# Edge-weighted sums of a graph network: block distances from GpSimd, one product and one sum per batch of lookups, three of eight one-hots on VectorE

**Trace summary.** How to read it: one execution, slowest core, us unless ns; L and a number is a source line. 1 busy time by engine, 2 the same in 40 slices (tenths; PEclk the granted TensorE clock), 3 DMA queues, 4 the chain that set the end, 5 groups by cost and what they waited for, 6 DMA issues and landing times. The chain is left out here.

```text
span 5974.6 us, 102074 instructions
## 1 busy us (share of the span) xinstructions
PE 4556.3 (76%) x29360; PEld 3314.4 (55%) x29704; DVE 3967.1 (66%) x14252; ACT 4092.3 (68%) x7923; POOL 4226.1 (71%) x4225
## 2 busy tenths in 40 slices
PE   5666666667999997886999999699999845555555
PEld 3666665544666655776555555455555534444544
DVE  5777777767888887997544444444444456676666
ACT  3888888767888787997444444444444458888885
POOL 2777777557777776655777777677777757777774
PEclk9888888858999998998999999799999865555556
DMA  4444444215666665873222222222222223333332
GB/s 148 133 132 133 133 133 134 84 50 150 165 167 163 165 162 157 261 223 108 57 59 60 58 60 57 58 60 58 60 58 60 55 69 81 83 83 83 83 83 60
DMA packets 417309, 625.09 MB, mean 105 GB/s; under 512 B 85708, under 2 KB 270646, under 8 KB 416646
## 3 DMA queue, kind: packets, MB, share of 16 engines
q0 software_dynamic: 151296, 339.07, 21.9%
q1 hardware_dynamic: 264326, 277.47, 16.2%
q10 hardware_dynamic: 1152, 2.01, 0.1%
HBM read 535.33 MB, written 82.91 MB: 103 GB/s over the span
## 5 line engine op out<-in xcount | busy, mean ns | idle before, releaser
L1362 POOL DMA_INDIRECT sum_rows<-tab_row,src_idx x1496 | 1450.7, 970 | 495.9 <-issue 453.4
L1428 PE MATMUL sum_pX<-sum_mask,sum_part 128*128 128x512 bf16 x5988 | 1373.1, 381 | 9.4 <-issue 0.7
L1389 ACT ACTIVATE sum_hot<-iota,local 128x128 f32<-128x128 f32 x1664 | 530.7, 389 | 875.7 <-PE sum_pA L1457 867.7
L1510 DVE TENSOR_TENSOR acc<-acc,sum_pA 128x128 f32 x1664 | 473.6, 285 | 956.9 <-PE sum_pA L1457 929.0
L780 POOL DMA_INDIRECT l_rows<-tab_qv,src_idx x832 | 794.2, 955 | 348.7 <-issue 246.7
L1428 PEld LDWEIGHTS sum_pX<-sum_mask,sum_part 128*128 128x128 bf16 x6174 | 607.6, 98 | 656.8 <-issue 9.5
L780 POOL DMA_INDIRECT l_rows<-tab_wh,src_idx x832 | 788.5, 948 | 258.1 <-issue 251.8
L426 POOL DMA_INDIRECT l_rows<-tab_ax,src_idx x768 | 767.1, 999 | 235.4 <-issue 233.8
L823 PE MATMUL l_pA<-l_hotA,l_wrow 128*128 128x128 f32 x3328 | 652.6, 359 | 97.2 <-ACT l_hotA L869 51.0
L865 ACT ACTIVATE l_hotA<-iota,local 128x128 f32<-128x128 f32 x1664 | 525.8, 386 | 204.0 <-PE l_pA L823 203.9
L823 PEld LDWEIGHTS l_pA<-l_hotA,l_wrow 128*128 128x128 f32 x3328 | 577.4, 261 | 115.1 <-ACT l_hotA L869 103.0
(11 more groups left out here) (312 smaller groups left out, 9543.4 us busy)
## 6 DMA issues: line engine op xcount, KB each, us to landing
l_line<-dst_at SPq DMA_DIRECT2D x312, 256.0 KB, 3.4
sum_rows<-spill SPq DMA_DIRECT2D x104, 512.0 KB
spill<-l_rows SPq DMA_DIRECT2D x96, 512.0 KB
sum_line<-src_lo SPq DMA_DIRECT2D x104, 256.0 KB
sum_rows<-tab_row,src_idx POOLq DMA_INDIRECT x1496
l_rows<-tab_qv,src_idx POOLq DMA_INDIRECT x832
l_rows<-tab_wh,src_idx POOLq DMA_INDIRECT x832
l_rows<-tab_ax,src_idx POOLq DMA_INDIRECT x768
```

What stands on the lines that cost most here:

```text
L1362: nc.gpsimd.indirect_dma_start(rows[:, g % R, u, :], None, tab_row, bass.IndirectOffsetOnAxis(src_idx[:, t:t + 1], 0)).then_inc(s_rows[g % ...
L1389: last = nc.scalar.activation(hot[:, q % HOTS, u, :], iota[:], ACT.Square, scale=-1.0, bias=local[:, t:t + 1])
L1428: last = nc.tensor.matmul(pX[:, k % 2, :], part[:, i, h, :], mask[:, step % MASKS, :], start=h == 0 and i == 0, stop=h == NB - 1 and i == 2)
L1510: nc.vector.tensor_tensor(acc[:, bass.ds(at, P)], acc[:, bass.ds(at, P)], pA[:, q % HOTS, u, :], ALU.add).then_inc(s_add, 1)
```

**Old kernel.**

| | before |
|---|---|
| time, median of 3 runs | 5968.1 us (5968.04 to 5969.85) |
| profiled execution | 5976.41 us, span 5974.6 us |
| weighted sums in the span | about 2368 to 2757 us |
| busy in 2475 to 2565 us (90 us) | PE 73.68, DVE 85.00, ACT 88.41, POOL 59.20 |
| granted TensorE clock there | 1.00 |

**Task.**

```python
    deg = jax.ops.segment_sum(ew_f, col_f, num_segments=n)
    dinv = jnp.where(deg > 0, jax.lax.rsqrt(deg), 0.0)
    norm = dinv[row_f] * ew_f * dinv[col_f]
    xt = x @ conv_w
    msg = xt[row_f] * norm[:, None]
    out = jax.ops.segment_sum(msg, col_f, num_segments=n)
    return out + conv_b
```

**Patch.** GpSimd computes, for each edge and each of the 49 blocks, the distance of the block from the edge's own (`block_off`, an array of 8x49 per partition, two batches ahead). VectorE picks with one product for all eight tiles (`pick_out`) and one sum over the 49 blocks (`find`), in place of eight instructions with an accumulated result. ScalarE makes five of the eight destination one-hots and a Relu over five; VectorE makes the other three by comparing (`one_hots`), between the weights and the low one-hot. TensorE waits for both sets. TensorE's lookup now waits for the product instead of the sum.

```diff
--- before.py
+++ after.py
@@ -1065,12 +1065,14 @@
             with Phase(nc) as cx:
                 L = name + "_"
                 RB, LB, SB, Q = 3, 4, 3, 4
+                BY_ACT = 5
                 hot = sb(L + "hot", [P, SB, TB, P], fp32, cx)
                 rows = sb(L + "rows", [P, RB, TB, F], fp32, cx)
                 wrow = sb(L + "wrow", [P, SB, TB, F], fp32, cx)
                 line = sb(L + "line", [P, LB, TB * P], bf16, cx)
                 hot_lo = sb(L + "hot_lo", [P, 2, TB * P], bf16, cx)
                 picked = sb(L + "picked", [P, 2, TB, NB], fp32, cx)
+                off = sb(L + "off", [P, 2, TB, NB], fp32, cx)
                 found = sb(L + "found", [P, 2, TB], fp32, cx)
                 wedge = sb(L + "wedge", [P, 2, TB], fp32, cx)
                 hi_i = sb(L + "hi_i", [P, T], i32, cx)
@@ -1088,6 +1090,9 @@
                 s_split = sem(cx, L + "s_split")
                 s_lo = sem(cx, L + "s_lo")
                 s_look = sem(cx, L + "s_look")
+                s_off = sem(cx, L + "s_off")
+                s_picked = sem(cx, L + "s_picked")
+                s_hotd = sem(cx, L + "s_hotd")
                 s_found = sem(cx, L + "s_found")
                 s_wedge = sem(cx, L + "s_wedge")
                 s_wrow = sem(cx, L + "s_wrow")
@@ -1102,8 +1107,8 @@
                 def of_group(v, g):
                     return v[:, g * GB:(g + 1) * GB, :]
 
-                with nc.Block() as block:
-                    @block.sync
+                with nc.Block() as blk:
+                    @blk.sync
                     def _(sp):
                         def load_line(n):
 
@@ -1127,9 +1132,20 @@
                             if n + LB - 1 < BATCHES:
                                 load_line(n + LB - 1)
 
-                    @block.gpsimd
+                    @blk.gpsimd
                     def _(pool):
+                        def block_off(n):
+
+                            if n >= 2:
+                                pool.wait_ge(s_picked, n - 1)
+                            nc.gpsimd.tensor_tensor(off[:, n % 2], iota[:, 0:NB].unsqueeze(1).to_broadcast([P, TB, NB]),
+                                                    hi_f[:, n * TB:(n + 1) * TB].unsqueeze(2).to_broadcast([P, TB, NB]),
+                                                    ALU.subtract).then_inc(s_off, 1)
+
                         nc.gpsimd.memset(acc[:], 0.0).then_inc(s_add, 1)
+                        pool.wait_ge(s_split, 7)
+                        block_off(0)
+                        block_off(1)
                         for n in range(BATCHES):
                             pool.wait_ge(s_wedge, n + 1)
                             pool.wait_ge(s_rows[n % RB], 16 * (n // RB + 1))
@@ -1138,6 +1154,8 @@
                             nc.gpsimd.tensor_tensor(wrow[:, n % SB], rows[:, n % RB],
                                                     wedge[:, n % 2].unsqueeze(2).to_broadcast([P, TB, F]), ALU.mult
                                                     ).then_inc(s_wrow, 1)
+                            if n + 2 < BATCHES:
+                                block_off(n + 2)
                             g = (n - BACK - AFTER) // EVERY
                             if n >= BACK + AFTER and (n - BACK - AFTER) % EVERY == 0 and g < GROUPS:
                                 own = of_group(keep, g)
@@ -1146,14 +1164,14 @@
                                                         .to_broadcast([P, GB, F]), ALU.mult).then_inc(s_scaled, 1)
                         pool.wait_ge(s_scaled, GROUPS)
 
-                    @block.tensor
+                    @blk.tensor
                     def _(pe):
                         def look_up(n):
 
                             b = n % 2
                             pe.wait_ge(s_lo, n + 1)
                             if n >= 2:
-                                pe.wait_ge(s_found, n - 1)
+                                pe.wait_ge(s_picked, n - 1)
                             for u in range(TB):
                                 for k in range(3):
                                     last = nc.tensor.matmul(pS[:, b, u, :], hot_lo[:, b, u * P:(u + 1) * P],
@@ -1164,6 +1182,7 @@
 
                             b = n % SB
                             pe.wait_ge(s_hot, n + 1)
+                            pe.wait_ge(s_hotd, n + 1)
                             pe.wait_ge(s_wrow, n + 1)
                             if n >= SB:
                                 pe.wait_ge(s_add, 1 + 2 * (n - SB + 1))
@@ -1186,22 +1205,22 @@
                                 look_up(n + 2)
                             sum_up(n)
 
-                    @block.scalar
+                    @blk.scalar
                     def _(act_e):
                         for n in range(BATCHES):
                             b = n % SB
                             if n >= SB:
                                 act_e.wait_ge(s_sum, n - SB + 1)
-                            for u in range(TB):
+                            for u in range(BY_ACT):
                                 t = n * TB + u
                                 last = nc.scalar.activation(hot[:, b, u, :], iota[:], ACT.Square, scale=-1.0,
                                                             bias=local[:, t:t + 1])
                             last.then_inc(s_square, 1)
                             act_e.wait_ge(s_square, n + 1)
-                            nc.scalar.activation(hot[:, b], hot[:, b], ACT.Relu, scale=-1.0, bias=one[:]
+                            nc.scalar.activation(hot[:, b, 0:BY_ACT], hot[:, b, 0:BY_ACT], ACT.Relu, scale=-1.0, bias=one[:]
                                                  ).then_inc(s_hot, 1)
 
-                    @block.vector
+                    @blk.vector
                     def _(dve):
                         def low_onehot(n):
 
@@ -1212,18 +1231,31 @@
                             nc.vector.tensor_scalar(hot_lo[:, b], line[:, n % LB], minus_p[:], 0.0, ALU.add, ALU.is_equal
                                                     ).then_inc(s_lo, 1)
 
-                        def find(n, u):
-
-                            b, t = n % 2, n * TB + u
-                            if u == 0:
-                                dve.wait_ge(s_look, n + 1)
-                                if n >= 2:
-                                    dve.wait_ge(s_wedge, n - 1)
-                            ins = nc.vector.scalar_tensor_tensor(picked[:, b, u, :], iota[:, 0:NB], hi_f[:, t:t + 1],
-                                                                 pS[:, b, u, :], ALU.is_equal, ALU.mult,
-                                                                 accum_out=found[:, b, u:u + 1])
-                            if u == TB - 1:
-                                ins.then_inc(s_found, 1)
+                        def pick_out(n):
+
+                            dve.wait_ge(s_look, n + 1)
+                            dve.wait_ge(s_off, n + 1)
+                            if n >= 2:
+                                dve.wait_ge(s_found, n - 1)
+                            nc.vector.scalar_tensor_tensor(picked[:, n % 2], off[:, n % 2], 0.0, pS[:, n % 2],
+                                                           ALU.is_equal, ALU.mult).then_inc(s_picked, 1)
+
+                        def find(n):
+
+                            dve.wait_ge(s_picked, n + 1)
+                            if n >= 2:
+                                dve.wait_ge(s_wedge, n - 1)
+                            nc.vector.tensor_reduce(found[:, n % 2], picked[:, n % 2], AX, ALU.add).then_inc(s_found, 1)
+
+                        def one_hots(n):
+
+                            if n >= SB:
+                                dve.wait_ge(s_sum, n - SB + 1)
+                            for u in range(BY_ACT, TB):
+                                t = n * TB + u
+                                last = nc.vector.tensor_scalar(hot[:, n % SB, u, :], iota[:], local[:, t:t + 1], None,
+                                                               ALU.is_equal)
+                            last.then_inc(s_hotd, 1)
 
                         def weigh_edges(n):
 
@@ -1265,13 +1297,17 @@
                                 _, at = nc.values_load_multi_w_load_instructions(
                                     base_q[0:1, (n - 3) * 2:(n - 2) * 2], engines=[dve.engine], min_val=0,
                                     max_val=ROWS - Q * P, skip_runtime_bounds_check_because="base_q holds nodes")
-                            for u in range(TB):
-                                if n < BATCHES:
-                                    find(n, u)
-                                if n >= 3 and u % Q == 1:
-                                    add(n - 3, u // Q, at[u // Q])
+                            if n < BATCHES:
+                                pick_out(n)
+                            if n >= 3:
+                                add(n - 3, 0, at[0])
+                            if n < BATCHES:
```

(4 more changed lines are left out.)

**Forecast.** It took VectorE and ScalarE as full at 3.56 us a batch; with turns against GpSimd, 6.0 us a batch gave about +250 us, or 5.2 us and +170 us. It predicted 6205 us, range 6120 to 6255.

**Outcome.** Slower: a run takes 3.4% more time than it did.

The changed kernel takes 6169.3 us (median of 4, 6166.8 to 6170.0) against 5968.1 us of the kernel before: a ratio of 1.0338, 95% interval 1.032 to 1.0355. The change costs 201 us.

What follows compares the result with a forecast made beforehand.

Steps and rivals of the forecast that it cites:

- The bound before: Edge-weighted sums, kernel before: VectorE and ScalarE both full, GpSimd idling 1.48 us for VectorE's weights; 3.56 us a batch.
- The exclusion: VectorE's tensor_scalar and GpSimd's operations exclude each other and take turns, as 1.80 us for 7 elements showed.
- GpSimd takes its turn among the one-hots: After the weights: two one-hots 0.4 us, GpSimd's product 1.9, third one-hot 0.1, block distances 0.75, then the low one-hot.
- milder branch: VectorE keeps its turn for the low one-hot: 5.2 us a batch and +170 us.
- likeliest branch: In the edge-weighted sums, block distances go before the low one-hot: 6.0 us a batch, about +250 us over 104 batches.
- the unhindered sum: VectorE's batch if nobody hinders it: 3.4 us, with three one-hots of 0.14 us, product and sum 0.48 us each.
- The way to the other side: VectorE's fast operations all precede GpSimd's product: 3.4 us a batch, kernel near 5950 us; faster given 0.09.

**Why the prediction was right, and where its sum was off.**

**The cause of the outcome.** The kernel became 201 us slower because the three destination one-hots were given to VectorE as fast `tensor_scalar` instructions placed right behind the edge weights, which is the moment at which GpSimd starts its product. Such an instruction and a GpSimd instruction exclude each other: in each batch the second one-hot took 1.94 us, until GpSimd's product of 1.90 us ended, and the third 0.88 us, until the block distances of 0.85 us ended, where an unhindered one took 0.27 us. A batch went from 3.56 to 5.47 us, and 104 times the 1.91 us is 199 us, close to the 198 us by which the stage grew. That it comes so near is in part chance: seven batches took 6.91 us, because GpSimd's third operation in them held the low one-hot too (about 10 us in all), and the first and last batches took less. The runs bear this out. With the one-hots back on ScalarE and all the rest of the change in place the kernel took 5959.2 us; with the one-hots alone moved it took 6175.3 us; with the changed kernel's own instructions, only the one-hots put before the weights, 5967.0 us; with the one-hots in their place but in a form that also writes its sum, and isn't held, 6056.1 us, the rest being the low one-hot, held in their place (1.53 us instead of 0.47 us). The kernel before took 5964.5 us beside them. TensorE's granted clock, 0.89 instead of 1.00, was not the cause: batches at 0.50 and at 1.00 both took 5.47 us.

**The bound before, right.** The prediction held VectorE and ScalarE both full at 3.56 us a batch. With VectorE relieved and ScalarE's eight one-hots kept, a batch still took 3.52 us and VectorE idled 0.82 us of it, while ScalarE showed 2.3 us of idle time in 250 us.

**The exclusion, right, and read from another stage.** In a later node stage of the kernel before, a VectorE `tensor_scalar` of 7 elements took 1.80 us and ended with a GpSimd operation, and a GpSimd product was held in turn, 2.49 us instead of 1.68 us. The Trainium skill, page "SBUF — State Buffer", section "Who interferes with whom", states that VectorE's second port pair is GpSimd's only one, that `tensor_scalar` in a two-port mode takes it, and that whoever issues first has it for the whole instruction. By that rule the second one-hot has to end with GpSimd's product, and the trace agrees: 2658.88 us against 2658.80 us. The same section excepts the form of `tensor_scalar` that also writes out its accumulator, and the trace agrees: 0.33 us each during the product.

**That GpSimd takes its turn among the one-hots, right; which one-hots it holds, partly wrong.** The prediction let two one-hots pass, held the third for the product and the low one-hot for the block distances. In fact GpSimd's product was issued 0.15 us after the first one-hot and 0.04 us before the second, so one passed, the second waited for the product, the third for the block distances, and the low one-hot ran free in most batches. The number of holds, one by each GpSimd operation, was as forecast. GpSimd's third operation in seven batches was left out of the forecast without a reason; it held the low one-hot and made those batches 1.44 us longer, where in the kernel before it had cost next to nothing (3.83 us, then 3.29 us). The forecast's milder branch, the low one-hot slipping through with no hold by the block distances and 170 us of loss, didn't happen. (Its own terms, the likeliest sum without the block distances, give 5.3 us and +180 us rather than 5.2 us and +170 us.)

**The mis-sized term.** The likeliest branch gave 6.0 us a batch and about +250 us; the batch took 5.47 us. From the weights to the start of the low one-hot the prediction summed 3.15 us and the trace shows 2.94 us: one free one-hot instead of two, so GpSimd's product starts 0.23 us and not 0.4 us after the weights. From there to the next weights it summed 2.9 us and the trace shows 2.53 us. Most of that is the low one-hot with the register loads behind it, put at 0.5 + 0.2 us; the next instruction starts 0.40 us after it. In the kernel before VectorE idled 0.18 us there, waiting for nothing that the trace shows (its row is below); in the changed kernel it shows no idle time at all.

```profile
2603.82 0.27 DVE L1222 SCALAR_TENSOR_TENSOR sum_picked<-iota,sum_hi_f,sum_pS 128x49 f32<-128x49 f32 x1 [0.18 <-issue]
```

That the registers are loaded while VectorE's queue stands still behind the held one-hots fits, but was not tested. Smaller terms were off both ways: the block distances took 0.85 us, not 0.75 us, and a free one-hot took 0.19 us to the next, not the 0.14 us of the unhindered sum. The product and the sum of 392 elements were put at 0.48 us as scaled from 0.683 us for 512; that scaling gives 0.52 us, each took 0.55 us, and they were followed after 0.47 us, so 0.48 us was right as a distance and not by its derivation. The forecast time of 6205 us lay between its two branches, 36 us over the measured one; that it is this near is in part luck of that middle, as the branch nearer to what ran would have been 49 us over.

**The way to the other side, rightly given little weight.** The prediction's rival was that all fast VectorE instructions go ahead of GpSimd's product and a batch falls to 3.4 us. GpSimd's product is issued 0.23 us after the weights, and by then only one of three one-hots has been issued. In the run with the one-hots ahead of the weights, where GpSimd is idle when they pass, a batch took 3.51 us; so another order takes the loss away, but no run came near the rival's 5950 us.

**Where the relief went.** Neither half of the change buys time here. The new lookups save 0.66 us a batch on VectorE (2.53 instead of 3.19 us between low one-hot and weights), but ScalarE, with all eight one-hots, is as full as VectorE was. Moving three one-hots relieves ScalarE, but then VectorE's and GpSimd's turns make a circle of 3.51 us even in the better order. Whether a kernel with both halves and no held instruction would go under that was not tried.

**What to carry to other kernels.**

Before giving VectorE another fast `tensor_scalar`, look at what GpSimd does at that point of the batch: the price is not the 0.2 us of the instruction but what is left of GpSimd's running operation, and GpSimd's next operation holds the one behind it again. Put such instructions together where GpSimd waits for work, here just ahead of the weights that start it, or use a form that isn't held. Order alone was worth about 200 us of 6169 us here. The sign in a profile is a group whose mean is several times its minimum (0.27 us minimum, 1.04 us mean) on an engine that shows no idle time.

**What the runs showed of the hardware that was not expected.**

- The turns go instruction by instruction, in the cases told here in the order of issue, and a GpSimd operation issued straight behind another does not shut a waiting VectorE instruction out: the second one-hot went at the product's end (2658.80 us) though the block distances were issued at 2658.75 us and took the same 0.85 us as in the run without one-hots on VectorE. One short instruction passes between two long ones; the next one, issued at 2658.80 us and so behind the block distances, doesn't.
- A longer instruction that passes in this gap does cost the other side: behind the low one-hot (0.47 us) the block distances took 1.03 us instead of 0.85 us.
- The weights, a `tensor_tensor` of 8 elements with both inputs in SBUF, were held too: 1.28 us instead of 0.16 us, to the end of GpSimd's scaling of `keep`, in the run without one-hots on VectorE.
- The accumulating form of the one-hot costs 0.33 us against 0.27 us and is issued every 0.27 us against 0.19 us. For 128 elements that was the whole price of not being held: all 312 took 0.33 to 0.34 us.
